# Layer-norm stage of a transformer block: a fourth input buffer, normalisation on VectorE alone, and the statistics issued behind the previous chunks' work

### What is the reference?

```python
def _layernorm(x, axis=-1, eps=1e-5):
    m = jnp.mean(x, axis=axis, keepdims=True)
    v = jnp.var(x, axis=axis, keepdims=True)
    return (x - m) / jnp.sqrt(v + eps)

# x: (2, 4096, 2048) f32; attention: 16 heads of 128, RoPE, causal
x = x + _layernorm(_L0_attn_ref(_layernorm(x), Wq, Wk, Wv, Wo))
# FFN: silu((x @ gate_w.T) * gate_s) * ((x @ up_w.T) * up_s) @ down_w.T * down_s
x = x + _layernorm(_L0_ffn_ref(_layernorm(x), gate_w, up_w, down_w, gate_s, up_s, down_s))
```

### Which lines change?

The stage gets four buffers `xa` and the load of chunk i waits for the normalisation of chunk i-4 instead of i-3. Both passes of every chunk run on VectorE. In the loop, `s_prep(i)` is added after `finish(i-2)` and `math(i-1)` instead of before them.

```diff
-            xa = [pe(nc.sbuf_tensor(f"xa{i}", [128, DC, 512], F32)) for i in range(3)]
+            xa = [pe(nc.sbuf_tensor(f"xa{i}", [128, DC, 512], F32)) for i in range(4)]
...
                 p.dat("s", lambda en: en.copy(rbc[:], psC[:]))
                 cp_tgt[j] = p.dat("s", lambda en: en.copy(bbc[:], psD[:]))
-                eng = "v" if j % 2 == 0 else "g"
+                eng = "v"
                 p.wt(eng, sS, cp_tgt[j])
-                srcb = xa[j % 3]
+                srcb = xa[j % 4]
...
             for i in range(10):
-                if i >= 3:
-                    p.wt("y", *norm[i - 3])
+                if i >= 4:
+                    p.wt("y", *norm[i - 4])
                 srch = (xctx_h[:, :, i * 512:(i + 1) * 512] if i < 8
                         else xq_h[:, :, (i - 8) * 512:(i - 7) * 512])
-                lds[i] = p.dma("y", f"xa{i % 3}", lambda en, s=srch, b=xa[i % 3]: en.dma_start(out=b[:], in_=s))
-                s_prep(i)
+                lds[i] = p.dma("y", f"xa{i % 4}", lambda en, s=srch, b=xa[i % 4]: en.dma_start(out=b[:], in_=s))
                 if i >= 2:
                     finish(i - 2)
                 if i >= 1:
                     math(i - 1)
+                s_prep(i)
```

More of the change, by code:

```diff
@@ L228, in s_prep @@
                     p.wt("s", sT, stats_tgt[i - 2])
-                s0 = p.dat("s", lambda en, b=xa[i % 3], q=xsq[i % 2]: en.activation(q[:], b[:], AF.Square))
+                s0 = p.dat("s", lambda en, b=xa[i % 4], q=xsq[i % 2]: en.activation(q[:], b[:], AF.Square))
                 p.wtd("t", lds[i])
@@ L234, in s_prep @@
                 for dc in range(DC):
-                    add_mm(b1, ones_cf[:], xa[i % 3][:, dc, :], dc == 0, dc == DC - 1)
+                    add_mm(b1, ones_cf[:], xa[i % 4][:, dc, :], dc == 0, dc == DC - 1)
                 p.wt("t", sS, s0)
```

### Where does the old version spend its time?

How to read it: one execution, slowest core, us unless ns; L and a number is a source line. 1 busy time by engine, 2 the same in 40 slices (tenths; PEclk the granted TensorE clock), 3 DMA queues, 4 the chain that set the end, 5 groups by cost and what they waited for, 6 DMA issues and landing times.

```text
span 4573.4 us, 34503 instructions; the slowest of 8 cores (4546.3 to 4573.4 us)
## 1 busy us (share of the span) xinstructions
PE 3131.8 (68%) x12448; PEld 1158.3 (25%) x12448; DVE 1309.6 (29%) x1239; ACT 739.2 (16%) x780; POOL 571.6 (12%) x297
## 2 busy tenths in 40 slices
PE   4323123699888885868887877652588888878880
PEld 1000001244434342311111111220133333333330
DVE  2132333255555452832222222025200000000012
ACT  2101010000000000034444444112100000000000
POOL 0220232000000000012333333000000000000004
PEclk8666557899999997978888888885699999989885
DMA  4323318501111115121111110312233333333323
GB/s 131 90 66 100 93 54 139 105 36 53 56 53 56 56 52 112 28 83 37 37 37 37 37 37 10 79 32 99 48 65 59 61 65 56 64 87 53 58 42 110
DMA packets 183206, 294.32 MB, mean 64 GB/s; under 512 B 6656, under 2 KB 121344, under 8 KB 180864
## 3 DMA queue, kind: packets, MB, share of 16 engines
q0 software_dynamic: 44352, 102.77, 13.4%
q1 hardware_dynamic: 138688, 189.34, 13.4%
HBM read 323.54 MB, written 71.30 MB: 86 GB/s over the span
## 4 chain that ended last, share of the span: by engine, by line
PE 62%; DVE 11%; DMA 9%; ACT 6%; POOL 6%; issue 3%; another core or an unknown queue 2%; POOLq 0%; ACTq 0%; DVEq 0%; SPq 0%
PE psA L159 22%; PE psB L159 18%; PE psD L159 7%; PE psC L159 6%; PE psE L159 6%; DMA xa<-xctx 3%; POOL lno L271 2%; ACT esb L547 2%; POOL lno L273 2%; DMA lns<-ln_scr 2%; POOL esb L557 1%; DVE hdn L737 1%; DMA xa<-xq 1%; ACT gt L734 1%
## 5 line engine op out<-in xcount | busy, mean ns | idle before, releaser
L159 PE MATMUL psA<-h,gsb 128*128 128x512 bf16 x1408 | 333.1, 398 | 157.1 <-DVE hdn L737 127.3
L557 POOL TENSOR_TENSOR esb<-esb,mask_sb 128x1024 bf16<-128x1024 bf16 x128 | 271.0, 2117 | 804.1 <-ACT esb L547 804.1
L159 PE MATMUL psA<-lns,wk_sb 128*128 128x512 bf16 x1024 | 242.3, 397 | 165.0 <-DMA lns<-ln_scr 87.2
L159 PE MATMUL psB<-h,usb 128*128 128x512 bf16 x1408 | 311.1, 379 | 0.0
L557 DVE TENSOR_TENSOR esb<-esb,mask_sb 128x1024 bf16<-128x1024 bf16 x128 | 104.4, 815 | 569.1 <-ACT esb L547 569.1
L737 DVE SCALAR_TENSOR_TENSOR hdn<-psB,us_sb,gt 128x1024 bf16<-128x1024 f32 x44 | 56.5, 1283 | 721.3 <-ACT gt L734 721.3
L159 PE MATMUL psD<-wv_sb,lns 128*128 128x512 bf16 x1024 | 236.7, 385 | 10.4 <-DMA wv_sb<-wv 10.4
L159 PE MATMUL psE<-esb,ones_c 128*1 128x512 bf16 x768 | 243.7, 400 | 0.0
L159 PE MATMUL psC<-wv_sb,lns 128*128 128x512 bf16 x1024 | 233.6, 381 | 8.4 <-DMA wv_sb<-wv 8.4
L159 PE MATMUL psD<-esb,vsb 128*128 128x512 bf16 x512 | 159.6, 394 | 111.7 <-POOL esb L557 79.1
L159 PE MATMUL psB<-lns,wk_sb 128*128 128x512 bf16 x1024 | 226.5, 379 | 4.9 <-DVE kout L302 4.9
(11 more groups left out here) (156 smaller groups left out, 3223.9 us busy)
## 6 DMA issues: line engine op xcount, KB each, us to landing
xa<-xctx SPq DMA_DIRECT2D x8, 4096.0 KB, 25.6
gsb<-wg POOLq DMA_DIRECT2D x44, 512.0 KB, 5.2
usb<-wu POOLq DMA_DIRECT2D x44, 512.0 KB, 7.2
dsb<-wd POOLq DMA_DIRECT2D x32, 704.0 KB, 6.2
ln_scr<-lno SPq DMA_DIRECT2D x10, 2048.0 KB, 10.7
lns<-ln_scr SPq DMA_DIRECT2D x8, 2048.0 KB, 10.9
k_scr<-kout SPq DMA_DIRECT2D x128, 128.0 KB, 1.8
v_scr<-vout SPq DMA_DIRECT2D x32, 512.0 KB, 2.6
```

The lines of the kernel that those rows point to most:

```text
L159: en.matmul(o, l, r, start=a, stop=z))
L557: en.tensor_mul(b[:], b[:], m)))
```

### What were the times without the change?

| | |
|---|---|
| time, median of 3 runs | 4581.52 us (4581.35 to 4591.12) |
| profiled execution | 4574.97 us; span of the slowest core 4573.4 us |
| mean granted TensorE clock, by core | 0.841 to 0.844 |
| busy share of the span | TensorE 68%, VectorE 29%, ScalarE 16%, GpSimd 12% |

### What was predicted before the run?

The prediction took a ring of waits, with no engine full, to bound the first stage; its last normalisation, near 88 + 9 x 33 = 385 us instead of 711, comes 326 us earlier, giving 4258 us, range 4222 to 4322.

### Faster or slower?

The edit saved 6.5% of the run time.

The changed kernel takes 4291.8 us at the median against 4588.4 us measured beside it: ratio 0.9349, 95% interval 0.9315 to 0.9383, some 299 us less by the ratio. In some executions of every kernel the cores of one die show a lower granted clock than the others and the time is some per cent longer; the ratios, and the times given under the experiments, leave these out.

What follows compares the result with a forecast made beforehand.

Steps and rivals of the forecast that it cites:

- The cause: First stage: moved preparation puts the broadcast for chunk i-1 behind the statistics of chunk i; the larger part of the gain.
- VectorE in GpSimd's place: First stage: moving odd chunks' normalisations to VectorE takes 5 x 16 = 80 us off the ring of waits.
- the ring through the load: First stage: normalisation of i-3 through load i to normalisation of i-1 advances two chunks in 66 us.
- The fourth buffer: First stage: by itself does nothing; SyncE issues in order, load i standing behind the store of chunk i-3.
- The later stages: Behind the barrier after the first stage: claimed unchanged.
- The forecast's way to slower: Later matmul stages: granted a lower clock, they lose over 330 us, ending near 4595 us; slower given 0.03.
- the new pace: First stage: the ring costs 33 us per chunk, 66 us for two.
- The saving of 326 us: First stage: last normalisation ends near 385 us instead of 711 us, 326 us earlier.
- The first normalisation: First stage: first broadcast can start at 66.6 us, so this ends near 88 us.
- about 12 us beside its two passes and the broadcast for its short operations, which is enough: First stage, VectorE: about 12 us remain for short operations beside the passes and broadcast, claimed enough.
- loads that overlap and slow each other: First stage, milder miss: the ring takes 40 us per chunk, ending near 4320 us; no separate chance given.

### Why was the prediction right, and where its sum was off?

**The cause.** The first stage loads a chunk, squares it on ScalarE and sums it on TensorE (the preparation, `s_prep`), makes scale and shift from the sums on VectorE (the arithmetic, `math`), and broadcasts these and normalises the chunk with two passes (the finish). The prediction said that the gain comes mostly from one thing: the scale and shift of a chunk are broadcast without waiting until the chunk two places on has been loaded and summed. That is the main cause of the measured outcome, and the runs show it. With the preparation moved behind the finish and the arithmetic, and nothing else changed, the kernel took 4339.5 us on average against 4589.1 us: 249.6 us of the 299 us. Between two normalisations of the kernel before stood a whole load (24.2 us) and whole statistics (19.0 us); with the new order alone one such pair served two chunks, and from one GpSimd normalisation to the next, two chunks on, it took 85.1 us instead of 148.0 us.

**VectorE in GpSimd's place.** The prediction gave 80 us to the five normalisations that leave GpSimd, 33.5 us there and 17.4 us on VectorE. That change alone measured 79 us. It held because in the old order each normalisation is a link of the chain. Beside the new order the same change is worth less, 299 - 250 = about 50 us: two chunks go from 85.1 us only to 2 x 37.3 = 74.6 us, because the ring through the load, which does get shorter, is no longer the longest (below). With that other ring out of the way, in the order with the square ahead of the square root, the kernel took 4268.7 us, 320 us less than before, near the 250 + 79 = 329 us of the two parts tried alone.

**The fourth buffer.** The prediction said that it does nothing, because SyncE issues in order and load i stands behind the store of chunk i-3. With three buffers the stage ended at 426.6 us, with four at 428.7 us, and the trace shows each load issued 0.65 us behind a store. The weaker wait was never the one that held the load. Whether a load put ahead of the store in SyncE's order would gain anything with four buffers was not tried.

**The later stages.** They were said to stay as they were: 3854.6 us before, 3856.0 us after. The forecast's way to slower, a lower clock behind the fuller first stage, did not show: the granted clock there was 0.88 in both.

**The term that was off.** The prediction put the new pace at 33 us per chunk and the time at 4258 us; measured were 36.9 us and 4291.8 us. (The saving of 326 us that it added up leaves 4255.5 us of the 4581.5 us before; the stated time lies 2.5 us above.) The first normalisation ended at 88.2 us, as forecast; nine intervals that are 3.9 us longer put the last one 35 us later than forecast, which is the whole miss. The step that failed is the one that left VectorE "about 12 us beside its two passes and the broadcast for its short operations, which is enough". The short operations do fit into 12 us. But between them and the broadcast stands work of two other engines that the sum left out. The new order puts the square root of chunk i-1 ahead of the square of chunk i on ScalarE, and that square root waits for VectorE to leave the chunk before; so the 7.0 us square, which the sum of squares needs, starts late, the 5.7 us sum of squares on TensorE starts later still, and the broadcast of chunk i-1 comes behind that sum. Link by link the ring is 17.4 us of passes, 3.1 us of statistics arithmetic up to the end of the square root, 7.0 us of square, 5.7 us of sums, 1.9 us of broadcast and 1.3 us of copies, with the gaps 37.3 us per chunk. The load's ring would allow 33 us, so this one sets the pace.

That the measured time lay inside the range, up to 4322 us, is in part luck. Its upper end was drawn for loads that overlap and slow each other, at 40 us per chunk. The loads were hardly slower, 25.9 us at the median against 25.6 us before; the slower pace came from the ring that the sum did not have.

An order that puts the square ahead of the square root (the preparation between the finish and the arithmetic) tests just this: the load's ring came back with 66.3 to 70.1 us for two chunks, 33 to 35 us per chunk, the stage ended 29.7 us earlier and the kernel took 4268.3 and 4269.1 us. The forecast's ring was thus a real one, and it belongs to another order than the one that was timed. What remains to 4258 us is 11 us. Of it 6 us lie in the stage, which ended at 399.0 us where the forecast's saving gives 718.8 - 326 = 392.8 us; the loads on that chain took 24.7 to 27.8 us where 25 were counted. The rest is not explained.

### What carries over to other kernels?

When several engines each run in order, follow a new order through every engine's queue, not only through the one whose wait it was meant to break: the next ring may run through an engine that looks idle (ScalarE was busy for 90 us of the first 500 in the changed kernel). Count how many chunks a ring advances, not only how long it is: the gain here came from one load and one statistics serving two chunks. A further buffer helps only if the instruction that fills it can get ahead in its own engine's order.

### What did the runs show of the hardware?

An operation of 512 elements on VectorE can be held until a large one on GpSimd beside it has ended. The kernel before, timeline (start us, us, engine):

```profile
152.05 17.42 POOL L271 TENSOR_TENSOR lno<-xa,rbc 128x8192 bf16<-128x8192 f32 x1 [150.14 <-ACT bbc L265]
152.84 3.34 DVE L252 RECIPROCAL st_r<-st_q 1x512 f32<-1x512 f32 x1 [38.16 <-ACT st_q L248]
156.28 13.73 DVE L253 SCALAR_TENSOR_TENSOR st_b<-st_m,st_r 1x512 f32<-1x512 f32 x1
169.61 16.02 POOL L273 TENSOR_TENSOR lno<-lno,bbc 128x8192 bf16<-128x8192 bf16 x1
```

The 1x512 product of two buffers took 13.73 us and ended at 170.01 us, right behind GpSimd's multiply pass, which ended at 169.47 us; the reciprocal, with one input, ran beside the same pass in its usual 3.34 us. Of the ten such products in the kernel before, the four that started beside a GpSimd multiply pass took 13.7 us and the other six 0.68 us. With all passes on VectorE that product takes 0.68 us each time:

```profile
L253 DVE SCALAR_TENSOR_TENSOR st_b<-st_m,st_r x10: 678/679/680, 56.9 to 396.3; 1x512 f32<-1x512 f32 x10
```

The Trainium skill, in "SBUF — State Buffer", section "Who interferes with whom", says that a VectorE instruction with two inputs in SBUF contends with a GpSimd instruction that reads SBUF, and that one with at most one such input, outside certain modes, does not; both halves agree with these rows. The delay cost nothing in the kernel before, where the broadcast waited longer for the next load and statistics anyway.

A pass on GpSimd took 17.42 and 16.02 us against 8.69 us on VectorE, 2.0 and 1.8 times as long. The Trainium skill, in "Trainium Architecture — The Big Picture", section "The five engines, in one table", calls streaming elementwise work there 2 times slower, which agrees.

The wait for the square costs TensorE more than the wait. These are the 16 matmuls of a sum of squares, in the changed kernel and in the order with the square ahead of the square root (timeline: start us, us, engine):

```profile
212.22 5.74 PE L159 MATMUL psA<-xsq,ones_c 128*1 128x512 bf16 x16 [7.57 <-ACT xsq L229]
...
158.83 3.62 PE L159 MATMUL psE<-xsq,ones_c 128*1 128x512 bf16 x16
```

In the first TensorE had stood idle for 7.57 us just before, and the mean granted clock of the stretch was 0.63, between the levels of 1.2 and 2.4 GHz; in the second they followed other matmuls without a gap, at 1.00, the level of 2.4 GHz. By these two rows about 2 us of the changed kernel's ring, an estimate, come from the clock.
